# A GNN and attention kernel on one core: edge counts in one pass per tile, an order of its own for each engine, no outputs on zeros in head 0, a third transpose of 128 columns

### What is the reference?

```
xn  = layernorm(x)
A   = counts of edges (destination, source) + identity      # 1250 x 1250
deg = row sums of A
x   = x + deg^-.5 * A @ (deg^-.5 * (xn @ Wg + bg))
s   = layernorm(x)
for each head h:
    q, k = rope(s @ Wq[h]), rope(s @ Wk[h])
    v    = sum_e gv[h,e] * (s @ Wv[h,e])       # gates: top 2 of 8 sigmoids
    o    = softmax(q k^T / 8) @ v
    src += sum_e go[h,e] * (o @ Wo[h,e])
y   = layernorm(s + src) * g1 + b1
out = x + layernorm(y + relu(y @ W1 + c1) @ W2 + c2) * g2 + b2
```

### What does the change do?

1. **Edge counts in one pass per tile.** The largest number of rounds among the five windows of a tile holds for all five. The first four chunks of each window come outside the loop, then one loop does four chunks of each of the five windows in each round. All share ten slots in turn. The sums of two windows share a bank and are copied together (three copies for a tile in place of five). ScalarE's order within a tile is new, and so is the place of the parts of the transform.
2. **The start.** `dst_rows` is loaded first, and VectorE begins when it is in; the plan gets its running sums on VectorE (`tour`); the copies of identity and iota come after it.
3. **Three orders.** TensorE, VectorE and ScalarE each have a list of their own. Low halves ("low", "low values") and high halves ("high") are entries. `weigh` waits for low halves and values pair by pair.
4. **Head 0** has no outputs of the pairs 3 and 4; the counters that others wait for are raised by hand. `wo` isn't cleared any more, and of `og` only the pads.
5. **The third transpose** is 128 columns wide.

```diff
-RING = (0, 1, 2, 5)
+PASS = VB * SLOTS
+RING = 10
+SUM_BANKS = (VB + 1) // 2
 @@ SyncE
-            sp.dma_start(gconst[:, :], gtab).then_inc(const_in, 16)
+            sp.dma_start(rows_i[:, :, :], dst_rows).then_inc(rows_in, 16)
             sp.dma_start(consts[:, :], ctab).then_inc(const_in, 16)
-            sp.dma_start(b1c[:, :], b1).then_inc(b1_in, 16)
-            sp.dma_start(rows_i[:, :, :], dst_rows).then_inc(edges_in, 16)
             sp.dma_start(edges_i[:, 0, :], src).then_inc(edges_in, 16)
             sp.dma_start(edges_i[:, 1, :], dst).then_inc(edges_in, 16)
+            sp.dma_start(gconst[:, :], gtab).then_inc(const_in, 16)
+            sp.dma_start(b1c[:, :], b1).then_inc(b1_in, 16)
 @@ GpSimd
-            for buf in (flat(wo_hi[:, :, :]), flat(wo_lo[:, :, :]), og_hi[:, :, :, :, :].rearrange("p a b c d -> p (a b c d)"),
-                        og_lo[:, :, :, :, :].rearrange("p a b c d -> p (a b c d)")):
-                pool.memset(buf.bitcast(F32), 0.0).then_inc(att_pads, 1)
+            for buf in (og_hi, og_lo):
+                pool.memset(buf[:, :, :, :, T:PITCH], 0.0).then_inc(att_pads, 1)
 @@ VectorE, counts
+            for b in range(NT):
+                rounds, before = following
+                for v in range(VB):
+                    for s in range(SLOTS):
+                        number = SLOTS * v + s
+                        slot, again = number % RING, number // RING
+                        if b:
+                            dve.wait_ge(hot_used[slot], PASS // RING * before + PASS // RING * b + again)
+                        elif again:
+                            dve.wait_ge(hot_used[slot], again)
+                        one_hot(slot, firsts[v] + s, v, b % 2)
+                    if v == 0:
+                        scale_of_tile(b)
+                    if v == 3:
+                        low_of_turned(b, 0, 6)
+                if b >= 1:
+                    add_self(b - 1)
+                with dve.Fori(0, rounds) as i:
+                    for v in range(VB):
+                        for s in range(SLOTS):
...
+                if b + 1 < NT:
+                    block_keys(b + 1)
+                    following = rounds_of(dve, b + 1)
+                    firsts = firsts_of(dve, b + 1)
+                if b >= 1:
+                    a_low(b - 1)
 @@ ScalarE, counts
+            for b in range(NT):
+                if b + 1 < NT:
+                    tile_statistics(b + 1)
+                high_of_turned(b, 0, 6)
+                if b >= 1:
+                    keep_raw(b - 1)
+                    a_high(b - 1)
+                for part in range(SUM_BANKS):
+                    take_sums(b, part)
 @@ TensorE, counts
+            parts = {1: range(0, 2), 2: range(2, 4), 3: range(4, 6), 5: range(6, KD)}
+            for b in range(NT):
+                rounds, before = following
+                for v in range(VB):
+                    if b and v % 2 == 0:
+                        pe.wait_ge(window_out, SUM_BANKS * (b - 1) + v // 2 + 1)
+                    for s in range(SLOTS):
...
+                    if v == 1:
+                        turn_tile(b, 0, xb[:, b % 2, :], 6)
...
+                    if v in parts and b >= 1:
+                        transform(b - 1, parts[v])
...
+                with pe.Fori(0, rounds) as i:
...
+                for v in range(VB):
+                    last = pe.matmul(window_sums(v)[:, 0:1], no_keys, iota16[:, 0:1], start=False, stop=True,
+                                     skip_group_check=True)
...
+                if b >= 1:
+                    transform(b - 1, parts[VB])
 @@ TensorE, heads
+            pe.sem_inc(o_ready, LATE)
-                    pe.transpose(ps16[0:P, bank, 2 * PITCH:2 * PITCH + T], tok[:, i, K_LO:K_LO + P], ident16[0:T, 0:T])\
+                    pe.transpose(ps16[:, bank, 2 * PITCH:2 * PITCH + T], tok[:, i, K_LO:K_LO + 2 * P], ident16[0:T, 0:T])\
                         .then_inc(tr_ready, 1)
 @@ weigh
-                    pe.wait_ge(plo_ready, ONE + KU * NCK * h + KU * (j + 1))
-                    if j == 0:
-                        pe.wait_ge(vt_ready, NT * (h + 1))
                     for t in range(NT):
+                        if a == 0 and t % 2 == 0:
+                            pe.wait_ge(plo_ready, ONE + KU * NCK * h + KU * j + t // 2 + 1)
+                        if a == 0 and j == 0:
+                            pe.wait_ge(vt_ready, NT * h + t + 1)
 @@ the walk, on each engine with its own list
-                for what, j, n in head_order():
+                for what, j, n in tensor_order():
-                    if what == "output":
+                    if what == "output" and (h or j < 3):
                         output(h, j, n)
```

More of the change, by code:

```diff
@@ L289, in build @@
         rstd_ready = sem("rstd_ready")
-        hot_used = [sem(f"hot_used{s}") for s in range(2 * SLOTS)]
+        hot_used = [sem(f"hot_used{s}") for s in range(RING)]
+        rows_in = sem("rows_in")
         keys_ready = sem("keys_ready")
@@ L409, in p_block @@
             return p32[:, (KU * j + u) % 2, :].rearrange("p (t s c) -> p t s c", t=2, s=CH)
[L411 to L468, removed]
@@ L906, in scale_of_tile @@
                 dve.reciprocal(rstd[:, t % 2:t % 2 + 1], std[:, t % 2:t % 2 + 1]).then_inc(rstd_ready, 1)
-            for s in range(SLOTS):
-                dve.sem_inc(hot_used[SLOTS + s], ONE)
             dve.wait_ge(plan_ready, 1)
             block_keys(0)
[L912 to L922, removed]
-                with dve.Fori(0, rounds) as i:
[L924 to L930, removed]
-                    block_keys(b + 1)
[L932 to L935, removed]
-                if v == 3 and b >= 1:
-                    add_self(b - 1)
-                if v == 4 and b >= 1:
@@ new lines, in _ @@
+            following = rounds_of(dve, 0)
+            firsts = firsts_of(dve, 0)
+            for b in range(NT):
[15 more added lines that the diff above has]
+                    add_self(b - 1)
+                with dve.Fori(0, rounds) as i:
+                    for v in range(VB):
+                        for s in range(SLOTS):
+                            number = SLOTS * v + s
+                            slot, again = number % RING, number // RING
+                            column = nc.s_assert_within(
+                                firsts[v] + SLOTS * (i + 1) + s, 0, ECOLS - 1,
+                                skip_runtime_bounds_check_because="the plan keeps every first chunk that far from the end")
+                            dve.wait_ge(hot_used[slot], PASS // RING * before + PASS // RING * i + PASS // RING * (b + 1) + again)
+                            one_hot(slot, column, v, b % 2)
+                if b + 1 < NT:
+                    block_keys(b + 1)
+                    following = rounds_of(dve, b + 1)
+                    firsts = firsts_of(dve, b + 1)
+                if b >= 1:
@@ L1793, in _ @@
                 pe.wait_ge(w_split, SPLIT * n_chunks * h + SPLIT * KD)
-                for what, j, n in head_order():
-                    if what == "project" and n < NT:
+                for what, j, n in tensor_order():
+                    if what == "project":
                         project(n)
```

223 lines of the change are left out of this document (145 added, 78 removed).

### What did one profiled run look like?

One profiled execution on the slowest core, in us unless ns is written; L12 is line 12 of the kernel. 1 busy time (PEld: TensorE's weight loads), 2 busy tenths in 40 slices (PEclk: granted clock), 3 DMA queues, 4 the chain that ended last, 5 costly groups with the idle time before them and its releaser, 6 DMA issues.

```text
span 3139.4 us, 54815 instructions
## 1 busy us (share of the span) xinstructions
PE 2882.3 (92%) x20307; PEld 1637.7 (52%) x20307; DVE 1947.5 (62%) x4489; ACT 1307.8 (42%) x2611; POOL 470.8 (15%) x336
## 2 busy tenths in 40 slices
PE   2777886999999999999999999999999999999988
PEld 1444444555555565656565655555555555555544
DVE  7666576565656566565656565656565656565775
ACT  1222443353534444444435353535262626262453
POOL 6000103111111111111101010102020202020330
PEclk9988998999999999999999999999999999999999
DMA  3221225220202121212111111111121212020344
GB/s 106 66 70 57 59 74 122 51 76 22 73 25 70 29 66 33 62 36 59 44 51 48 47 53 43 52 43 52 43 63 32 68 28 71 24 75 20 89 97 118
DMA packets 94393, 181.76 MB, mean 58 GB/s; under 512 B 8451, under 2 KB 56119, under 8 KB 94013
## 3 DMA queue, kind: packets, MB, share of 16 engines
q1 hardware_dynamic: 46170, 120.90, 12.8%
q10 hardware_dynamic: 43794, 41.93, 5.7%
q0 software_dynamic: 4176, 15.49, 2.4%
HBM read 161.00 MB, written 22.40 MB: 58 GB/s over the span
## 4 chain that ended last, share of the span: by engine, by line
PE 70%; DVE 13%; ACT 8%; issue 5%; DVEq 2%; ACTq 1%; DMA 1%; POOL 0%; SPq 0%; POOLq 0%
PE ps L1686 24%; PE ps L1718 21%; PE ps L1703 7%; PE ps L1781 3%; ACT pT L1400 3%; ACT p L1398 2%; PE ps L1766 2%; PE ps L1858 2%; PE ps L1747 2%; DVE v L1072 2%; PE ps L1767 2%; PE ps L1557 1%; DVEq L559 1%; PE ps L1836 1%; DVE h_hi L883 1%
## 5 line engine op out<-in xcount | busy, mean ns | idle before, releaser
L1686 PE MATMUL ps<-wo_hi,og_hi 128*128 128x512 f16 x1312 | 497.7, 379 | 3.0 <-DVE arena L1106 1.5
L1686 PE MATMUL ps<-wo_hi,og_lo 128*128 128x512 f16 x1312 | 497.1, 379 | 0.0
L1686 PE MATMUL ps<-wo_lo,og_hi 128*128 128x512 f16 x1312 | 497.1, 379 | 0.0
L1718 PE MATMUL ps<-wqkv_hi,xT_hi 128*128 128x512 f16 x1280 | 485.8, 379 | 0.0
L1718 PE MATMUL ps<-wqkv_lo,xT_hi 128*128 128x512 f16 x1280 | 485.6, 379 | 0.0
L1718 PE MATMUL ps<-wqkv_hi,xT_lo 128*128 128x512 f16 x1280 | 485.5, 379 | 0.0
L1100 DVE TENSOR_TENSOR pT<-p,pT 125x500 f16<-125x500 f32 x400 | 278.7, 697 | 223.6 <-ACT pT L1400 223.6
L1070 DVE TENSOR_TENSOR vprod<-ps,gv 125x512 f32<-125x512 f32 x160 | 110.3, 690 | 415.1 <-PE ps L1718 415.1
L753 POOL TENSOR_TENSOR wo_lo<-stage,wo_hi 128x1024 f16<-128x1024 f32 x64 | 136.4, 2130 | 1536.2 <-ACT stage L1433 1536.2
L1398 ACT ACTIVATE p<-ps,consts 125x500 f32<-125x500 f32 x400 | 269.7, 674 | 231.7 <-PE ps L1767 176.7
L1382 ACT ACTIVATE vt<-v 125x64 f16<-125x64 f32 x160 | 41.1, 257 | 716.7 <-DVE v L1072 716.7
(11 more groups left out here) (272 smaller groups left out, 5204.0 us busy)
## 6 DMA issues: line engine op xcount, KB each, us to landing
stage<-wqkv SPq DMA_DIRECT2D x128, 320.0 KB, 3.0
go_b<-goT_dram ACTq DMA_DIRECT2D x160, 250.0 KB, 4.5
stage<-wo SPq DMA_DIRECT2D x64, 512.0 KB, 3.9
xb<-x SPq DMA_DIRECT2D x20, 448.0 KB
a_dram<-h_hi SPq DMA_DIRECT2D x10, 560.0 KB
h_lo<-a_dram SPq DMA_DIRECT2D x10, 560.0 KB
x_dram<-xb SPq DMA_DIRECT2D x10, 500.0 KB
x_dram<-rowvecs POOLq DMA_DIRECT2D x10, 500.0 KB, 21.7
```

The source lines that it names most:

```text
L1686: last = pe.matmul(ps[:, 6 + half, :], o_part_[:, j % 2, k, a, :], w_part[:, k, half * HALF:(half + 1) * HALF], start=(k == 0 and o_part_ ...
L1718: last = pe.matmul(ps[:, values_bank(i), :], x_part[:, k, i, :], w_part[:, k, 2 * P:WQKV], start=(k == 0 and x_part is xT_hi and w_part is ...
```

### What were the times without the change?

| | |
|---|---|
| median of 3 runs | 3139.75 us (3137.66 to 3141.16) |
| the profiled execution's own time | 3141.18 us |
| its span, first to last instruction | 3139.4 us |
| TensorE busy (matmuls) | 2882.3 us, 92% of the span |
| VectorE busy | 1947.5 us, 62% |
| ScalarE busy | 1307.8 us, 42% |
| GpSimd busy | 470.8 us, 15% |
| mean granted TensorE clock | 0.982 |
| chain that ended last | TensorE 70%, VectorE 13%, ScalarE 8% |

### What was predicted before the run?

TensorE was taken to bound the heads (97% busy), a chain of waits the edge counts. Terms -32.5 - 42 - 3 - 7.7 + 11 + 3 - 5 = -76 from 3141.2 gave 3065, as median 3064 us; range 3015 to 3105.

### Faster or slower?

Change in run time: -1.8%.

The changed kernel takes **3083.47 us** (median of 4 runs, 3080.41 to 3086.25), the kernel before 3138.74 beside it: a ratio of 0.9823, 95% interval 0.9806 to 0.984. Predicted were 3064 us, within 3015 to 3105. The profiled execution has a span of 3080.7 us, against 3139.4.

What follows compares the result with a forecast made beforehand.

Steps and rivals of the forecast that it cites:

- The third transpose: TensorE's 64-wide transpose costs 0.20 us too much in steps; at 128 wide, 160 of them save 32.5 us.
- Separate orders: In the heads, own orders per engine cut waits from 5.8 to 3.0 us a head: -42 for fifteen, head 0 -3.
- The term -7.7: Head 0 without its eight outputs: value tile 6 starts at 64.3 us rather than 72; bounds 0 and -20.7.
- the forecast of the heads: The 16 heads and the tail together: 85 us less predicted.
- Edge counts: Count stage: the chain through a tile grows from 27.3 to 28.7 us, +11 for eight tiles, +3 at the stage's end.
- E + 17.4 + 0.2 + 0.4 + 2.6: Count tile, from its turn's start E: last one-hots end at 17.4, then 0.2, closings 0.4, last transform part 2.6 us.
- Rival 3: TensorE's clock stays low through the loop of counts: 21 us more, 3085; chance 0.12.
- The seven register loads are hidden in that wait: Count stage: VectorE's loads cost nothing, covered while it waits for ScalarE's high half, a new wait of 7.0 us.
- The start: Before tile 1: first one-hot at 24 us instead of 34.00, partly lost to GpSimd's splits; -5, bounds 0 and -10.
- Rivals: Other outcomes: faster count stage 0.18, head waits vanish 0.14, low clock 0.12, transpose durations only 0.06, VectorE falls behind 0.04.
- The first: The count stage gains, a tile taking 24 us: 3024 in total; chance 0.18.

Runs made afterwards that it cites:

- part_ahead: Changed kernel with only the last two of eight transform parts of a tile moved ahead of the loop of counts: 3081.30 us, ratio 0.9814.
- The last run: Against the kernel with splits off GpSimd and constant copies moved: in tile 0, VectorE's last two low halves behind its loop, register loads behind window four; 3001.48 us.

### Why the prediction came out as it did

**The third transpose.** Right, and the cause is shown as far as the prediction took it, "not few columns cost, but the 64-wide form": 65 wide gains the same. It was mis-sized by a little: -36 for -32.5, a head's 2.24 us for 2.0.

**Separate orders.** Right in size: 3.03 us a head for 2.8, on top of the transposes. The waits were named at the right places (measured are steps between starts beyond the usual ones): last value tile 0.59 for 0.75 (of which the row shows 0.42, its rest is the modelled tail of a matmul), rough tile 7 0.27 for 0.35, outputs' turn 0.50 for 0.6, weighing 1 0.29 and the scores before it 0.35 for 0.65. But the prediction put it all on the orders; about a fifth of it comes from a part of the diff that it didn't price, the weighing's waits per pair of tiles.

**Head 0.** The term -7.7 failed in size: the products cost 4.2 us. The row maxima were in the sum, at 1.75 us each, and the trace has waits of 1.87. What the prediction left out is the clock: it took rough tiles and scores at the full clock's steps, and they ran at 0.50. TensorE is busy 9.68 us from 606.70 to 622.68; by an estimate from that row the full clock would have halved them, which is about what value tile 6 is late: it starts 69.0 us into the head, not 64.3 (and 73.7 in the run with the products).

**The heads as a whole.** That the forecast of the heads is right to 4 us is partly luck. The third transpose gave some 3 us more than its term and so did the orders with the weighing's waits, and head 0's products 3.5 us less.

**Edge counts.** The step that failed is "the last part ... 2.6" in the sum E + 17.4 + 0.2 + 0.4 + 2.6. Everything up to there holds: windows 0 to 4 counted at E + 12.9 (12.6 said), VectorE's last one-hot at E + 17.9 (17.4). Then the part took 4.31, 1.7 more, which the text had only as a bound ("the last part at the low clock costs up to 2.6 more"). A tile takes 30.5 for 28.7, which makes the 15 us of the miss; the prediction's own terms add up to 28.5, 0.2 less than it wrote. The part's 1.7 is most of it, yet not by itself: had the part taken 2.6, the register loads would have held the low half until about 225.8, so that some 1.3 of the 1.7 could have been had, by an estimate from the rows. Rival 3 had the right place and the wrong time: in the loop itself the full clock is granted, it falls behind it.

"The seven register loads are hidden in that wait" was true, by 1.3 us. It also meant that the chain had a twin. The prediction's path named one holder where two ended together. By that path alone moving the part would have gained some 35 us, as the rival of the run part_ahead has it; the run gained nothing that can be told.

**The start.** -5 failed: +0.4. The plan is ready at 23.0, but the first one-hot starts at 30.64, not at 24. Two costs took the gain. The loads ahead of the first one-hot are 5.21 us, not 2 to 3, and another 5.50 stand bare ahead of tile 1, where TensorE has nothing else to do; in the run with the loads ahead of the loop tile 1 turns 5.5 us earlier. And the first one-hot, when issued, is held by GpSimd for 2 us (2.21 against 0.28). The prediction knew of both, and let half of the ten us through. The Trainium skill, SBUF — State Buffer, section Who interferes with whom, says that whoever has the shared port pair keeps it for the whole instruction; by that rule one-hots go only between GpSimd's, and the trace agrees: with the splits gone they take 0.28 or 0.29. That their removal gained 2 us, which isn't told from nothing, and not 12 goes back to the landing of the weight chunks and to the register loads, 8.9 us of idling on VectorE. The last run confirms it: it took VectorE out from behind both and gained 8.6.

**Rivals.** None of the five came. The first (a faster count stage) needed two more edits to be had: with the part and the loads ahead of the loop a tile takes 24.5 us and the kernel 3026.60, where the rival has 24 and 3024.

### What carries over to other kernels?

When a wait is removed on paper, ask what ends within a microsecond or two of it on the other engines, register loads included, for these show in no busy time: here the part alone gained nothing that can be told, part and loads 57 us. In this kernel what is placed behind the loop of counts had to be priced at the lower clock (4.31 us against 2.59), and work taken off TensorE as cover may cost it its clock (1.00 with the products of head 0, 0.61 without, in the same 22 us). A tile of 65 columns can be cheaper than one of 64 when its neighbours are full-width.

### What did the runs show of the hardware?

- A 64-wide transpose between full-width matmuls costs 0.21 us in steps (0.15 and 0.17 against 0.06 and 0.05); 65 or 128 wide add nothing to the usual steps.
- Loads of registers from a row in SBUF by VectorE's sequencer: seven of them 5.2 to 5.5 us.
- In the run with one order, a wait of 1.58 us that ends at 1405.36 is followed by steps of 0.21 us for matmuls of 250 columns, which take 0.11 elsewhere, and by a granted clock of 0.62 from 1405.36 to 1409.90; a head's mean is 0.99. The kernel before has waits of 1.08 and 1.23 and keeps 1.00. The stretch behind the wait, then the timeline of that run:

```profile
1405.36:1409.90 4.54, 4.54 (x48) 3.69 (x49) 3.14 (x6) 2.52 (x5) 0.00 (x0) 0.62 0.24 68
...
1405.36 0.48 PE L1858 MATMUL ps<-consts,o 125*128 125x125 f32 x2 [1.58 <-DVE o L1179]
...
1406.89 0.41 PE L1834 MATMUL ps<-qb,kb 65*128 65x250 f16 x1
1407.09 0.41 PE L1833 MATMUL ps<-qkT 128*128 128x250 f16 x1
1407.30 0.41 PE L1834 MATMUL ps<-qb,kb 65*128 65x250 f16 x1
```

Why the clock falls behind the loop of counts, when it was granted in full within it, no run here shows.
